# A bound on the row gathers of a two-layer sparse graph kernel

## The edit

A lane that belongs to no row (`LANE` of it is 0) gets 16384 added to its index, which was held between 0 and 8192 before and is now only held above 0. The gathers carry a bound of 8192 and skip a lane whose index is above it. As skipped lanes leave what the buffer held, `G` is cleared at the start and the four second-stage buffers between the two stages.

```diff
+SKIPPED = 16384.0
...
-            sp.wait_ge(spare_ready, 2)
+            sp.wait_ge(spare_ready, 3)
...
+            nc.gpsimd.memset(G[:], 0.0).then_inc(spare_ready, 1)
...
-                        in_offset=bass.IndirectOffsetOnAxis(ap=gather_at[:, par, c:c + 1], axis=0)) \
+                        in_offset=bass.IndirectOffsetOnAxis(ap=gather_at[:, par, c:c + 1], axis=0),
+                        bounds_check=N, oob_is_err=False) \
...
             for par in range(2):
                 pool.wait_ge(stored1[par], 16 * T // 2)
+            nc.gpsimd.memset(wide[:, 0].bitcast(F32)[:, 0:DEEP * CHUNKS * ROW], 0.0).then_inc(lanes_cleared, 1)
+            pool.wait_ge(lanes_cleared, 1)
             pool.wait_ge(flag_ready, 1)
...
-            MARKS = 23
+            MARKS = 24
...
+                    mark(nc.vector.tensor_scalar(no_edge[:], by_edge[odd][:, :, LANE], 0.0, SKIPPED,
+                                                 ALU.is_equal, ALU.mult))
...
-                    nc.vector.tensor_scalar(edge_node[:, t, :], node_1[:], 0.0, float(N), ALU.max, ALU.min)
+                    nc.vector.scalar_tensor_tensor(edge_node[:, t, :], node_1[:], 0.0, no_edge[:],
+                                                   ALU.max, ALU.add)
...
-                    nc.vector.tensor_scalar(gather_at[:, odd], node_1[:], 0.0, float(N), ALU.max, ALU.min) \
+                    nc.vector.scalar_tensor_tensor(gather_at[:, odd], node_1[:], 0.0, no_edge[:],
+                                                   ALU.max, ALU.add) \
                         .then_inc(listed, 1)
```

More of the change, by code:

```diff
@@ L168, in build @@
         node_1 = sb("node_1", [P, CHUNKS])
+        no_edge = sb("no_edge", [P, CHUNKS])
         gather_at = sb("gather_at", [P, 2, CHUNKS], U32)
@@ L290, in build @@
         flag_ready = sem("flag_ready")
+        lanes_cleared = sem("lanes_cleared")
         b_at = sem("b_at")
```

## The program it belongs to

```python
x   = jax.random.normal(..., (8192, 128), jnp.float32)
adj = jax.random.bernoulli(..., 0.000488281, (8192, 8192)).astype(jnp.int32)

def layer0(x, adj, W, a):
    h = x @ W
    e = leaky_relu((h @ a[:128])[:, None] + (h @ a[128:])[None, :], 0.01)
    att = softmax(where(adj > 0, e, -1e12), axis=1)
    return elu(att @ h)

def layer1(f, adj, Wq, Wk):
    att = softmax(where(adj > 0, cosine(f @ Wk.T, f @ Wq.T), -9e15), axis=1)
    prop = att @ f                       # f itself for a row without an edge
    return 0.5 * prop + 0.5 * f

x = x + layer0(relu(layernorm(x)), adj, W, a)
x = x + layer1(relu(layernorm(x)), adj, Wq, Wk)
```

## The kernel as it stood

| | |
|---|---|
| median of 3 runs | 1317.18 us (1314.08 to 1320.17) |
| profiled execution | 1313.87 us, span 1312.1 us |
| VectorE (DVE) busy | 1014.7 us, 77% |
| GpSimd (POOL) busy | 853.2 us, 65% |
| ScalarE (ACT) busy | 790.4 us, 60% |
| TensorE (PE) busy | 757.3 us, 58% |
| gathers' DMA queue | 20480 packets, 43.29 MB |
| the other loads' and stores' queue | 48148 packets, 285.69 MB |

### Profiler output for the unedited kernel

One profiled execution on the slowest core, in us unless ns is written; L12 is line 12 of the kernel. 1 busy time (PEld: TensorE's weight loads), 2 busy tenths in 40 slices (PEclk: granted clock), 3 DMA queues, 4 the chain that ended last, 5 costly groups with the idle time before them and its releaser, 6 DMA issues.

```text
span 1312.1 us, 24032 instructions
## 1 busy us (share of the span) xinstructions
PE 757.3 (58%) x3096; PEld 624.3 (48%) x3096; DVE 1014.7 (77%) x5240; ACT 790.4 (60%) x1377; POOL 853.2 (65%) x941
## 2 busy tenths in 40 slices
PE   3643446555655655665565566653556665666655
PEld 3533334444434544453454444533555665666655
DVE  5887799999999999999999999952555555555555
ACT  4878688889889888988888988431111111111110
POOL 4525466666766666676666666745777777777774
PEclk9655555555555555555555555555677667666676
DMA  8999999999999999999999998111322333323322
GB/s 243 313 347 400 346 370 373 390 379 383 372 382 381 375 392 380 379 386 371 371 378 384 381 382 317 40 29 38 64 64 64 62 67 64 64 64 64 64 65 52
DMA packets 68653, 329.24 MB, mean 251 GB/s; under 512 B 14994, under 2 KB 39956, under 8 KB 52244
## 3 DMA queue, kind: packets, MB, share of 16 engines
q1 hardware_dynamic: 48148, 285.69, 56.8%
q0 software_dynamic: 20480, 43.29, 13.5%
HBM read 316.08 MB, written 12.85 MB: 251 GB/s over the span
## 4 chain that ended last, share of the span: by engine, by line
issue 31%; POOL 26%; DVE 19%; DMA 15%; ACT 3%; DVEq 3%; PE 2%; POOLq 1%; ACTq 0%; SPq 0%
POOL wide L783 15%; DMA G<-rows,gather_at 9%; POOL G L783 5%; DMA wide<-rows,gather_at 3%; POOL collect L809 3%; DVE at L1136 3%; ACT packed L869 2%; DMA rows<-stage 2%; DVE top L1133 2%; DVE cand_b L1212 1%; POOL rs L800 1%; DVE collect L1174 1%; DVEq L69 1%; DVE row_info L1221 1%; POOL invs L817 1%
## 5 line engine op out<-in xcount | busy, mean ns | idle before, releaser
L869 ACT ACTIVATE packed<-wide,base_bias 128x2048 uint8<-128x2048 int32 (+1 forms) x256 | 510.0, 1992 | 5.3 <-DVE edge_mid L1170 5.3
L783 POOL DMA_INDIRECT G<-rows,gather_at x320 | 317.1, 991 | 155.5 <-PE bank L1031 66.6
L783 POOL DMA_INDIRECT wide<-rows,gather_at x320 | 306.2, 957 | 104.7 <-issue 100.7
L1057 PE MATMUL bank<-H,spread 128*128 (+1 forms) x640 | 133.8, 382 | 154.4 <-DVE spread L1376 154.4
L951 ACT ACTIVATE weight<-logit 128x5 f32<-128x5 f32 x64 | 13.3, 208 | 344.2 <-DVE logit L1405 344.2
L1018 PE MATMUL bank<-count,tri 128*128 128x1 f32 x128 | 35.9, 350 | 281.2 <-DVE count L1252 281.2
L1057 PEld LDWEIGHTS bank<-H,spread 128*128 128x128 f32 x640 | 117.1, 277 | 169.8 <-issue 142.0
L1031 PEld LDWEIGHTS bank<-G,collect 128*128 128x128 f32 x640 | 142.9, 331 | 107.5 <-issue 92.4
L1031 PE MATMUL bank<-G,collect 128*128 128x130 f32 x640 | 160.4, 437 | 38.9 <-DVE collect L1174 38.7
L1133 DVE MAX8 top<-packed 128x8 f32<-128x512 f32 x256 | 175.2, 685 | 1.5
L1136 DVE FIND_INDEX8 at<-top,packed 128x8 uint32<-128x512 f32 x256 | 175.0, 684 | 0.0
(11 more groups left out here) (143 smaller groups left out, 1390.8 us busy)
## 6 DMA issues: line engine op xcount, KB each, us to landing
wide<-in_adj SPq DMA_DIRECT2D x128, 2048.0 KB, 8.0
G<-rows,gather_at POOLq DMA_INDIRECT x320
wide<-rows,gather_at POOLq DMA_INDIRECT x320
rows<-stage SPq DMA_DIRECT2D x16, 264.0 KB, 5.8
rows<-stage SPq DMA_DIRECT2D x64, 66.0 KB, 7.3
out_rows<-hp SPq DMA_DIRECT2D x64, 64.0 KB, 2.6
w0x<-in_w SPq DMA_DIRECT2D x1, 64.0 KB, 1.8
wq_sb<-in_wq SPq DMA_DIRECT2D x1, 64.0 KB, 2.1
```

The lines of the kernel that those rows point to most:

```text
L783: nc.gpsimd.indirect_dma_start(out=buffer[:, ph, c, :], out_offset=None, in_=table, in_offset=bass.IndirectOffsetOnAxis(ap=gather_at[:, pa ...
L869: nc.scalar.activation(packed_row(par, g), loaded, ACT.Identity, bias=base_bias[:], accum_out=entries[:, t, bass.ds(g, 1)]).then_inc(segs_ ...
L1057: last = nc.tensor.matmul(u_edge[odd][c], spread[:, odd, c * P:(c + 1) * P], H[:, s - 1, :], start=True, stop=True)
```

## Measured

Run time stayed within half a per cent, up by 0.4%.

The changed kernel takes 1321.81 us (median of 8 runs, 1320.21 to 1323.46) against 1317.21 us for the kernel before in the same runs. The ratio is 1.004 (95% interval 1.002 to 1.0059): slower, by 4.6 us or 0.35%. The profiled execution took 1323.46 us, with a span of 1321.7 us. The two profiled executions lie 9.6 us apart, more than the medians do, because that of before (1313.87 us) is one of the shorter of its kernel's runs (1311.02 to 1321.35 us) and that of after the longest of its own.

A forecast was written before the change was run, and what follows sets the result against it. The prediction took VectorE to bound the first stage and GpSimd's gathers the second. To 1317 us it added 8 for VectorE's instruction and 3 for the clearing, making 1328 us, between 1275 and 1385 us.

The forecast's parts named there:

- The forecast of 1328 us, slower: Whole kernel: 1328 us; chance 0.52 for slower, 0.33 for faster, 0.15 for the same within 0.5%.
- If GpSimd's work stays 0.94 us: Second stage: GpSimd's own work on each of 320 gathers stays 0.94 us despite bound and skipped lanes, giving 1328 us.
- The sensitivity beside it: Second stage: each 0.1 us more on a gather costs 32 us; testing every index against a bound could bring that.
- Transfers set the pace in neither stage: Both stages: skipped lanes lighten only transfers, which bound neither stage, so the sum counts no gain from them.
- short issue gaps: First stage: VectorE, busy 674 of 740 us, has only short issue gaps between its work of about 12 us a tile.
- GpSimd writes fewer transfers for skipped lanes: Second stage: a fifth of 0.94 us saved on 320 gathers gives back 60 us, making 1268 us; faster had chance 0.33.
- 0.07 to 0.2 us a tile: First stage: one added VectorE instruction and two tensor operands cost this on each of 64 tiles, 5 to 13 us.
- 1 to 4 us: Between the stages: clearing 2640 values a lane ahead of the first second-stage gather costs this, in a 7.4 us gap.

## Afterwards

### Why the prediction was right on the side and wrong on the size and its reasons

**The main cause.** The kernel became 4.6 us slower (0.35%), as what was left of two larger terms of opposite sign. The bound costs GpSimd 0.053 us on every gather (0.944 to 0.997 us), whether or not a lane is skipped, and in the second stage GpSimd issues 320 gathers back to back, so these take 15 to 19 us longer: the bound put on those gathers alone made the kernel before 15.5 us slower (1333.1 us). Skipping gives 18.9 us back (1340.7 us with the bound and no skipping, 1321.8 us with it), nearly all in the first stage, where VectorE waits for gathered rows (the stretch of the first-stage gathers is 17.2 us shorter). Between these two lie 7.6 us for the rest of the change without skipping, the first-stage bounds, VectorE's instruction and the clearings together (1340.7 less 1333.1 us). The three add up to the measured difference by the way they are formed, each from one run to the next, so their sum proves nothing. The 7.6 us are rough: the runs with the bound on the second-stage gathers alone spread over 6 us, those with the bound and no skipping over 11 us.

**The forecast of 1328 us, slower.** The side was right, and 1321.8 us lies in the range of 1275 to 1385 us; but a change of 11 us was forecast and 4.6 us came, within the half per cent to which the prediction had given 0.15. Two errors of opposite sign nearly cancelled, so that the time came close was luck, and proves none of the reasons.

**"If GpSimd's work stays 0.94 us", the likeliest case.** This step failed: the work became 0.997 us, on gathers that skip nothing too. The prediction had named the bound as something that could cost this, but left it out of its sum. The sensitivity beside it was right: 32 us for each 0.1 us a gather gives 17 us for 0.053, and the stretch of the second-stage gathers grew from 402.4 to between 418 and 421 us in all five profiled kernels that have the bound there, and was 401.8 us in the changed kernel when its second stage had neither bound nor skipping. That GpSimd spends the time on testing the indices, as the prediction guessed, is not shown.

**"Transfers set the pace in neither stage".** This failed for the first stage, and it was the larger error, since it left the whole gain of skipping out of the sum. It was read from VectorE's share of busy time, 674 of 740 us, and a steady 375 GB/s. But the same row shows the DMA engines busy 0.97 of that stretch, more than VectorE's 0.91, and VectorE's remaining time was not only "short issue gaps": its longest wait in all was for gathered rows. The view of waits (us in total, times, longest), 90 to 880 us of the kernel before:

```profile
DVE z L1200 <- DMA G<-rows,gather_at: 32.4, 26, 5.8
```

With the bound and no skipping that wait is 46.1 us, with skipping 26.2 us, and the first-stage gathers' stretch falls from 778.3 to 761.1 us. For the second stage the step held: there the DMA share fell from 0.28 to 0.20 and the stretch of the gathers did not shrink.

**Why skipping is worth more than its bytes.** Lanes that belong to no row all fetched the same row. With the bound, and each such lane fetching a row of its own, at the same 43.29 MB, the kernel took 1326.4 instead of 1340.7 us, and VectorE's wait was 28.8 instead of 46.1 us. So about 14.3 of the 18.9 us come from no longer sending some 123 lanes a tile to one row, and only about 4.6 us, which is near the noise, from not fetching at all.

**"GpSimd writes fewer transfers for skipped lanes", the strongest way to a faster kernel at 1268 us.** It did not happen: no gather is under 992 ns, though the fifth of each tile skips nearly everything, and the queue has 20480 packets as before, in which a skipped lane still moves 4 bytes. The Trainium skill, page Perfetto Trace Analysis, section "DMA Instruction — SWDGE (GPSIMD)", says that the profile's interval of such a DMA ends when GpSimd has generated the descriptors and not when the data has moved. The trace agrees in that the interval ends before the data have landed: in the changed kernel the second-stage gather takes 1.00 us on GpSimd, while the page's list of DMA issues has 2.6 us as its median from issue to landing:

```profile
wide<-rows,gather_at POOLq DMA_INDIRECT x320, 2.6
```

**"0.07 to 0.2 us a tile" for VectorE, 5 to 13 us.** This failed on size: nothing of it can be seen in the time. The new instruction lasts 158 ns, and VectorE's busy time grew by 4.0 us in all (1014.7 to 1018.7 us), but the median distance of two tiles on VectorE (the starts of the operation that first reads the gathered rows, in the steady part of the first stage) was 12.11 us before and 12.02 us after. Before, VectorE idled about 0.2 us in every second tile ahead of the operation that the new instruction now precedes (5.1 us in all, 0.2 after), so the instruction fills a gap. Since skipping also shortens VectorE's waits, the tiles in which it waited for no other engine and no transfer are the better measure: their median distance was 12.11 us before, 12.02 us after, and 12.02 us with the bound and no skipping. That the instruction fills the gap exactly is argued and not shown by a run of its own.

**"1 to 4 us" for the clearing.** It takes 2.30 us, but without it the kernel took 1322.8 us, which can't be told from the 1321.8 us with it. What hides its price isn't shown.

**What stays open.** How the 7.6 us divide between the first stage's bounded gathers (1.056 us on average there, 0.991 before) and scatter; VectorE's wait for gathered rows is 8.1 us longer with all gathers bounded and no skipping than with the second stage's bounded alone (46.1 and 38.0 us), but the first stage of the unchanged code alone differed by 6 us between two profiles. What different rows for the lanes without a row would give with no bound at all wasn't tried. And why GpSimd's first second-stage gather follows its last operation of the first stage after 7.44 us in the kernel before, but after 5.0 us in the changed kernel without the clearing.

### What to carry to other kernels

Price an option of an instruction on the engine that issues it first. Here the bound on an indirect DMA cost every gather 0.05 us, and paid only where gathered rows were waited for. That is the first stage alone, and the bound and the skipping there without those of the second stage made 1306.7 us, 0.9% faster than the kernel before. Where idle lanes all fetch the same row, try different rows first: with the bound, that alone was worth 14.3 us here. And a high busy share should not be taken for "nothing waits" before the waits themselves have been read.

### What the runs showed of the hardware

- The bound added 0.053 us to a gather of 128 rows on GpSimd (0.944 to 0.997 us median), the same for gathers that skip nothing and for gathers that skip almost all.
- Skipped lanes removed bytes and not packets: 20480 packets with 43.29 and with 35.02 MB; a skipped lane still moved 4 of its 528 bytes.
- The same bytes took 14.1% of the DMA engines' time when about 123 lanes of a tile's 640 fetched one row, and 11.6% when these lanes fetched different, neighbouring rows. In the first stage, beside the adjacency's loads, this was worth 14.3 us of the whole.
